# Cross-attention and expert kernel: when the next expert's rows are turned, and which PSUM banks the output tiles use

**Profile.** How to read it: one execution, slowest core, us unless ns; L and a number is a source line. 1 busy time by engine, 2 the same in 40 slices (tenths; PEclk the granted TensorE clock), 3 DMA queues, 4 the chain that set the end, 5 groups by cost and what they waited for, 6 DMA issues and landing times. The chain is left out here.

```text
span 2647.9 us, 31192 instructions
## 1 busy us (share of the span) xinstructions
PE 2515.6 (95%) x11384; PEld 1863.8 (70%) x11384; DVE 1268.3 (48%) x2321; ACT 711.6 (27%) x1089; POOL 799.0 (30%) x766
## 2 busy tenths in 40 slices
PE   7999999999899998999989999989999999999997
PEld 5454545455454545777768779888899788998986
DVE  2144544462636444664543554444545454545544
ACT  0121212122121212122222333333333333333332
POOL 1200111212030301111034443454444545345343
PEclk9999999999999999999999999999999999999998
DMA  4101001010101011141444555454554555455452
GB/s 168 34 16 66 14 32 48 17 64 16 64 17 64 17 64 64 64 141 53 172 131 148 177 159 173 166 172 139 169 174 146 181 168 184 134 171 181 136 193 90
DMA packets 133930, 290.49 MB, mean 110 GB/s; under 512 B 25063, under 2 KB 25063, under 8 KB 131809
## 3 DMA queue, kind: packets, MB, share of 16 engines
q1 hardware_dynamic: 89536, 181.91, 20.1%
q0 software_dynamic: 44320, 107.64, 13.0%
HBM read 233.54 MB, written 77.10 MB: 117 GB/s over the span
## 5 line engine op out<-in xcount | busy, mean ns | idle before, releaser
L63 PE MATMUL ps_exp<-xeT_hi,ew_hi 128*128 x1472 | 501.1, 340 | 18.0 <-DVE yo L1508 11.8
L65 PE MATMUL ps_exp<-xeT_hi,ew_lo 128*128 x1472 | 491.3, 334 | 0.0
L64 PE MATMUL ps_exp<-xeT_lo,ew_hi 128*128 x1472 | 490.7, 333 | 0.0
L316 POOL DMA_INDIRECT xe<-xn,slots x165 | 234.6, 1422 | 485.0 <-PE ps_exp L1377 439.0
L63 PEld LDWEIGHTS ps_exp<-xeT_hi,ew_hi 128*128 128x128 f32 x1472 | 279.3, 190 | 37.4 <-issue 25.5
L65 PEld LDWEIGHTS ps_exp<-xeT_hi,ew_lo 128*128 128x128 f32 x1472 | 278.9, 189 | 13.2
L64 PEld LDWEIGHTS ps_exp<-xeT_lo,ew_hi 128*128 128x128 f32 x1472 | 279.4, 190 | 12.1
L1482 DVE TENSOR_TENSOR gate_e<-ps_exp,sil_e 128x320 f32<-128x320 f32 (+2 forms) x184 | 100.3, 545 | 389.6 <-ACT sil_e L1449 389.6
L269 POOL TENSOR_SCALAR veps<-mv 128x4 f32<-128x4 f32 x32 | 15.1, 471 | 863.1 <-DVE mv L282 863.1
L1449 ACT ACTIVATE sil_e<-ps_exp 128x320 f32<-128x320 f32 (+2 forms) x184 | 88.7, 482 | 657.3 <-PE ps_exp L65 592.7
L850 PE MATMUL ps_att<-V,probsT 128*128 128x512 f32 x544 | 253.7, 609 | 4.5 <-ACT probsT L941 4.1
(11 more groups left out here) (192 smaller groups left out, 3639.8 us busy)
## 6 DMA issues: line engine op xcount, KB each, us to landing
w_raw<-in_L_ffn_w SPq DMA_DIRECT2D x98, 1024.0 KB, 5.3
XN<-in_x SPq DMA_DIRECT2D x8, 1024.0 KB, 5.3
T<-in_x SPq DMA_DIRECT2D x8, 1024.0 KB, 5.2
x<-A SPq DMA_DIRECT2D x8, 1024.0 KB, 4.2
xn<-H SPq DMA_DIRECT2D x8, 1024.0 KB, 4.3
xn2T<-T SPq DMA_DIRECT2D x8, 1024.0 KB, 4.3
xT<-xn2T SPq DMA_DIRECT2D x8, 1024.0 KB, 10.4
x1t<-x SPq DMA_DIRECT2D x8, 1024.0 KB, 6.1
```

Of the source, the lines that this page charges most:

```text
L63: pe.matmul(out, lhsT[0], rhs[0], start=start, stop=False)
L64: pe.matmul(out, lhsT[0], rhs[1], start=False, stop=False)
L65: return pe.matmul(out, lhsT[1], rhs[0], start=False, stop=stop)
L316: pool.indirect_dma_start(out=self.xe[:, t, :], out_offset=None, in_=self.xn_dram, in_offset=bass.IndirectOffsetOnAxis(ap=self.slots[:, e ...
```

**Old kernel.**

| | before |
|---|---|
| median of 3 runs | 2651.99 us (2648.57 to 2654.05) |
| profiled execution, its time | 2649.65 us |
| its span | 2647.9 us |
| TensorE (PE) busy | 2515.6 us (95%) |
| TensorE weight loads (PEld) busy | 1863.8 us (70%) |
| VectorE (DVE) busy | 1268.3 us (48%) |
| GpSimd (POOL) busy | 799.0 us (30%) |
| ScalarE (ACT) busy | 711.6 us (27%) |
| mean granted clock of TensorE | 0.982 of full speed |

**Computes.**

```python
cap = int(1.25 * N * K / E)          # 640 places for each of 32 experts
xe = xp[buf_tok].reshape(E, cap, DIM)          # rows of the tokens of each expert
h = silu(einsum('ecd,edh->ech', xe, w1)) * einsum('ecd,edh->ech', xe, w3)
out = einsum('ech,ehd->ecd', h, w2) * buf_w.reshape(E, cap, 1)
y = zeros((N + 1, DIM)).at[buf_tok].add(out.reshape(E * cap, DIM))[:N]
return (y + z).reshape(shape)          # z: the shared expert
```

**Patch.** Before, block c of the next expert's rows is turned behind the unit (or pair of units) of h that has the same number; now it is turned ahead of it. ScalarE's and VectorE's part of the work moves with it. So that the rows of expert e + 1 can be turned at the start of expert e, the very first expert's rows now have a buffer of their own, `xe[0]`, and all others go through `xe[1]`; the wait of GpSimd ahead of the second gather is gone. The output tiles are made, added and scattered in the order 0 to 4, where before it was 4, 3, 0, 1, 2, and in banks 6, 7, 4, 5, 3; before they were 4, 5, 0, 1, 2 at width 640 and 2, 3, 4, 5 at the others. VectorE splits the next `w3` ahead of the third output tile, where before it did so ahead of the second. TensorE's first wait in an expert is for two output tiles to be read out, where before it was for all but one.

```diff
--- before.py
+++ after.py
@@ -38,8 +38,6 @@
 KB = 1024
 ARENA_KB = 172
 
-LEAVE = [4, 3, 0, 1, 2]
-
 
 class Tally:
 
@@ -120,7 +118,7 @@
              for n, kbs in (("w1", (140, 148)), ("w3", (100, 44)), ("w2", (156, 164)))]
         ahead = FirstExpert(nc, keep, (w1, w3, w2), xn_dram, table, W,
                             raw=[at(f"w_raw{m}", 8 * m, [P, C, D]) for m in range(3)],
-                            xe=at("xe", 24, [P, ST, D]))
+                            xe=[at(f"xe{u}", 24 + 10 * u, [P, ST, D]) for u in range(2)])
         e = {"xT": tuple(at(f"xeT_{part}", kb, [P, 2, C, CAP], F32R) for part, kb in (("hi", 52), ("lo", 72))),
              "sil": at("sil_e", 92, [P, 2, 512]), "gate": at("gate_e", 96, [P, 2, 512]),
              "gs": tuple(at(f"ge_{part}", kb, [P, C, CAP], F32R) for part, kb in (("hi", 108), ("lo", 118))),
@@ -314,7 +312,7 @@
     def gather(self, pool, e):
         for t in range(ST):
             pool.indirect_dma_start(
-                out=self.xe[:, t, :], out_offset=None, in_=self.xn_dram,
+                out=self.xe[min(e, 1)][:, t, :], out_offset=None, in_=self.xn_dram,
                 in_offset=bass.IndirectOffsetOnAxis(ap=self.slots[:, e % E, t, 0:1], axis=0)
             ).then_inc(self.s["gathered"], 16)
 
@@ -1294,7 +1292,7 @@
         s.update(ahead.s)
         gathered, raw_split = s["gathered"], ahead.raw_split
         block = ctx.enter_context(nc.Block())
-        TURN = 6
+        TURN, O_BANKS = 6, (6, 7, 4, 5, 3)
 
         def each_expert(eng, body):
 
@@ -1327,14 +1325,10 @@
             part = width // halves
             return [(hc, slice(h * part, (h + 1) * part)) for hc in range(C) for h in range(halves)]
 
-        def o_banks(width):
-            return [4, 5, 0, 1, 2] if width > 512 else [2, 3, 4, 5]
-
         def tiles_of(width):
 
             tiles = -(-width // P)
-            order = [t for t in LEAVE if t < tiles]
-            return [(n, t, min(P, width - t * P), 1 if n else ST + 1 - tiles) for n, t in enumerate(order)]
+            return [(t, min(P, width - t * P), 1 if t < tiles - 1 else ST - t) for t in range(tiles)]
 
         @block.sync
         def _(sp):
@@ -1346,7 +1340,6 @@
 
         @block.gpsimd
         def _(pool):
-            pool.wait_ge(s["turned"], C)
             ahead.gather(pool, 1)
             pool.wait_ge(shared.s["y_stored"], 16 * B * G)
             pool.memset(yo[:], 0.0).then_inc(s["yo_zeroed"], 1)
@@ -1362,8 +1355,8 @@
                 if e + 2 <= E:
                     pool.wait_ge(s["turned"], C * (e + 2))
                     ahead.gather(pool, e + 2)
-                for n, t in enumerate(LEAVE):
-                    pool.wait_ge(s["o_ready"], ST * (e + 1) + n + 1)
+                for t in range(ST):
+                    pool.wait_ge(s["o_ready"], ST * (e + 1) + t + 1)
                     pool.indirect_dma_start(
                         out=out, out_offset=bass.IndirectOffsetOnAxis(ap=slots[:, e, t, 0:1], axis=0),
                         in_=yo[:, t, :], in_offset=None, bounds_check=N - 1, oob_is_err=False
@@ -1372,7 +1365,7 @@
 
         @block.tensor
         def _(pe):
-            def turn(c, bank):
+            def turn(xe, c, bank):
                 for t in range(ST):
                     mm = pe.transpose(ps[:, bank + t // GT, t % GT * P:(t % GT + 1) * P], xe[:, t, c * P:(c + 1) * P],
                                       ident[:])
@@ -1380,7 +1373,7 @@
 
             pe.wait_ge(gathered, 16 * ST)
             for c in range(C):
-                turn(c, 2 * c)
+                turn(xe[0], c, 2 * c)
 
             def expert(e, width):
                 units = units_of(width)
@@ -1388,9 +1381,12 @@
                 now = bass.ds(e & 1, 1)
                 for n, (hc, cut) in enumerate(units):
                     if n == 0:
-                        pe.wait_ge(s["xT_split"], e * C + C)
-                        pe.wait_ge(s["o_ready"], e * ST + ST - 1)
-                    elif n == 1:
+                        pe.wait_ge(gathered, e * (16 * ST) + 32 * ST)
+                        pe.wait_ge(s["o_ready"], e * ST + 2)
+                    if n % per_turn == 0:
+                        pe.wait_ge(s["xT_split"], e * C + C + n // per_turn)
+                        turn(xe[1], n // per_turn, TURN)
+                    if n == 1:
                         pe.wait_ge(s["o_ready"], e * ST + ST)
                     elif n >= 3:
                         pe.wait_ge(s["gated"], e * (2 * C) + by * (n - 2))
@@ -1403,29 +1399,24 @@
                                         tuple(x[:, now, d, cut].rearrange("p a n -> p (a n)") for x in xT),
                                         d == 0, d == C - 1)
                     mm.then_inc(s["h_made"], by)
-                    if n % per_turn == per_turn - 1:
-                        c = n // per_turn
-                        if c == 0:
-                            pe.wait_ge(gathered, e * (16 * ST) + 32 * ST)
-                        pe.wait_ge(s["xT_split"], e * C + C + c)
-                        turn(c, TURN)
-                banks, tiles = o_banks(width), tiles_of(width)
-
-                def o_part(n, t, rows, hc):
-                    return matmul(pe, ps[0:rows, banks[n], :], tuple(g[:, hc, t * P:t * P + rows] for g in gs),
+                tiles = tiles_of(width)
+
+                def o_part(t, rows, hc):
+                    return matmul(pe, ps[0:rows, O_BANKS[t], :], tuple(g[:, hc, t * P:t * P + rows] for g in gs),
                                   tuple(w[:, hc, :] for w in W[2]), hc == 0, hc == C - 1)
 
                 pe.wait_ge(raw_split[2], e + 1)
+                pe.wait_ge(s["xT_split"], e * C + 2 * C)
                 pe.wait_ge(s["g_split"], e * (2 * C) + 2 * C - 2)
-                for n, t, rows, stands_for in tiles[:2]:
+                for t, rows, stands_for in tiles[:2]:
                     for hc in range(C - 1):
-                        o_part(n, t, rows, hc)
+                        o_part(t, rows, hc)
                 pe.wait_ge(s["g_split"], e * (2 * C) + 2 * C)
-                for n, t, rows, stands_for in tiles[:2]:
-                    o_part(n, t, rows, C - 1).then_inc(s["o_made"], stands_for)
-                for n, t, rows, stands_for in tiles[2:]:
+                for t, rows, stands_for in tiles[:2]:
+                    o_part(t, rows, C - 1).then_inc(s["o_made"], stands_for)
+                for t, rows, stands_for in tiles[2:]:
                     for hc in range(C):
-                        mm = o_part(n, t, rows, hc)
+                        mm = o_part(t, rows, hc)
                     mm.then_inc(s["o_made"], stands_for)
 
             each_expert(pe, expert)
@@ -1443,6 +1434,12 @@
                 following = bass.ds((e + 1) & 1, 1)
                 for n, (hc, cut) in enumerate(units):
                     w = cut.stop - cut.start
+                    if n % per_turn == 0:
+                        c = n // per_turn
+                        act.wait_ge(s["turned"], e * C + C + c + 1)
+                        act.copy(xT[0][:, following, c, :].rearrange("p a n -> p (a n)"),
+                                 ps[:, TURN:TURN + 2, :].rearrange("p k n -> p (k n)")[:, 0:CAP]
+                                 ).then_inc(s["xT_hi"], 1)
                     act.wait_ge(s["h_made"], e * (2 * C) + by * (n + 1))
                     if n >= 2:
                         act.wait_ge(s["gated"], e * (2 * C) + by * (n - 1))
@@ -1451,12 +1448,6 @@
                     act.copy(gs[0][:, hc, cut], gate[:, n % 2, 0:w]).then_inc(s["gate_hi"], by)
                     if n == per_turn:
                         ahead.split_hi(act, e, 2)
-                    if n % per_turn == per_turn - 1:
-                        c = n // per_turn
-                        act.wait_ge(s["turned"], e * C + C + c + 1)
-                        act.copy(xT[0][:, following, c, :].rearrange("p a n -> p (a n)"),
-                                 ps[:, TURN:TURN + 2, :].rearrange("p k n -> p (k n)")[:, 0:CAP]
-                                 ).then_inc(s["xT_hi"], 1)
                 for m in range(2):
                     ahead.split_hi(act, e + 1, m)
 
@@ -1478,6 +1469,13 @@
                 following = bass.ds((e + 1) & 1, 1)
                 for n, (hc, cut) in enumerate(units):
                     w = cut.stop - cut.start
+                    if n % per_turn == 0:
+                        c = n // per_turn
+                        dve.wait_ge(s["xT_hi"], e * C + C + c + 1)
+                        dve.tensor_tensor(xT[1][:, following, c, :].rearrange("p a n -> p (a n)"),
+                                          ps[:, TURN:TURN + 2, :].rearrange("p k n -> p (k n)")[:, 0:CAP],
+                                          xT[0][:, following, c, :].bitcast(F32).rearrange("p a n -> p (a n)"),
+                                          ALU.subtract).then_inc(s["xT_split"], 1)
                     dve.wait_ge(s["silu_made"], e * (2 * C) + by * (n + 1))
```

(17 more changed lines are left out.)

**Estimate beforehand.** The prediction took TensorE to bound the kernel in the stage of the experts, with only its waits to be won. Its terms, 2652.0 - 12.4 + 3.5 + 1, gave about 2644 us, range 2637 to 2653.

**After the run.** The kernel needs nearly the same time, 0.49% less.

| | before | after |
|---|---|---|
| median of 6 runs | 2651.46 us (2648.55 to 2654.05) | 2638.06 us (2636.76 to 2639.60) |
| ratio to before, 95% interval | | 0.9951 (0.9939 to 0.9964) |
| span of the profiled execution | 2647.9 us | 2637.9 us |
| mean granted clock of TensorE | 0.982 | 0.981 |

A forecast was written before the change was run, and what follows sets the result against it.

The forecast's parts named there:

- the 11.8 us of waiting for an output tile go: Start of an expert after a narrow one: TensorE's 7 waits for the second output tile's read-out vanish, minus 11.8 us.
- the 27.4 us of waiting for the turned block's split stay: Third turn in experts 384 or 512 wide: TensorE's 18 waits for the block's split, 27.4 us, remain unchanged.
- the first expert pays 3.5 us: First expert: needs its second gather at once, landing about 1394 where unit 0 began near 1391, plus 3.5 us.
- 1 us for gathers that come late: Other experts' gathers: started and needed one unit earlier, slack about 5 us; plus 1 us for a few late ones.
- The rival in the prediction: Some 8 narrow experts: 7.8 us landings make turn 0 wait about 2.5 us each, plus 20, 2663 us; slower: chance 0.10.

**Why the kernel became faster, and where the prediction was off.**

**The main cause.** VectorE used to split the next expert's `w3` (2.28 us) between reading out the first and the second output tile. After a narrow expert, whose third and last tile keeps TensorE busy for only 2.7 us more, TensorE then stood waiting for the second tile. Moving that split behind the second read ended this wait, 1.9 us at each of 7 experts. With that one edit alone on the old kernel the time ratio was 0.9953 (0.9939 to 0.9968), the full change's is 0.9951; the full change with only that edit undone was back at 1.0007 (0.9997 to 1.0016). Turning the rows ahead of the units, by itself, gave 1.0009 (0.9998 to 1.0020): no gain.

**Predicted: the 11.8 us of waiting for an output tile go, with both tiles read ahead of the split and free banks.** Right in mechanism: the wait is gone. The free banks, which the prediction named as well, are not needed: the old banks with the moved split gave the same time. The size was taken from the waits (11.8 us); by the matmuls' starts the 7 places give 13.4 us, more than the idle time that the table of waits shows (a narrow expert's second phase, up to the next expert, was 10.12 us long and is 8.21). That term was 1.6 us too small.

**Predicted: the 27.4 us of waiting for the turned block's split stay.** Right: 28.1 us, again 18 times. Behind the second unit ScalarE and VectorE split `w2`, and only then the turned block whose banks TensorE needs next; in one narrow expert after the change VectorE's split of `w2` started at 2408.53, the block's at 2410.74, and TensorE turned the next one at 2411.61, 2.04 us late. The turn that waits stands between the third and the fourth unit in both kernels, not between the second and the third as the prediction says; it was the third turn and is the fourth. A reader who took "turned ahead" for an earlier turn would have counted this as the gain.

**Predicted: the first expert pays 3.5 us, as its second gather lands at about 1394 where the first unit of h began near 1391.** The step that missed. It pays 5.0 us. The first turn on the gathered rows came at 1396.56, and the first unit had begun at 1389.84: both ends were off. Against the start of the stage the first matmul of h came after 13.1 us, before after 6.2. Of these 6.9 us, 0.5 is the first turn itself, which stood behind the first unit before, and 1.5 come back in a shorter gap ahead of the second expert (4.3 to 2.8 us between matmuls), for which no run shows a reason.

The prediction let the gather's landing follow its start. With GpSimd's wait put back in the new kernel, the gather started 3.7 us later and TensorE's wait grew by only 0.9 us. From the end of the last issue to TensorE's use the early gather needed 5.6 us and the late one 2.9: the early one ran while 2 MB of weights were loaded (396 GB/s at a DMA share of 1.04). With these loads held back it needed 3.4 us and the wait fell from 8.2 to 5.9 us. In the Trainium skill, "DMA: Bandwidth & Descriptors", section "Issuing engines are not separate DMA queues", transfers started by SyncE and by GpSimd run interleaved on the same 16 DMA engines; the trace agrees with that. The clock has a small part: while TensorE idled, its granted clock was 0.50 (the 1.2 GHz level), and it was 0.51 on average from 1391 to 1401 us. The first turn took 0.97 us up to the next matmul, where before it took 0.46, and the 48 matmuls behind it 8.85 us, where before they took 8.67.

**Predicted: 1 us for gathers that come late.** None came late: in the loop, after the first expert, TensorE never waited for the gathered rows, where before it did so once, for 0.6 us.

**The rival in the prediction, landings of 7.8 us at each narrow expert, 2663 us,** did not occur. The gathers' median from issue to landing after the change was 3.7 us, the longest 7.1.

**The sum.** 8 us were forecast, 13 came in the medians and 10.0 in the profiled executions. By the starts of the matmuls the latter are made up of 13.4 us at the 7 narrow experts and 3.0 us of small gains that the prediction put at nothing (1.0 at the second expert, 1.2 at the nine other experts of 512, 0.8 at those of 640), less 5.0 at the first expert, 0.6 in the first phases of the narrow experts, where the clock fell four times in place of three, and 0.8 by which the stage began later. That the forecast lies so near is in part luck: the gain at the narrow experts was 1.6 us too small and the cost at the first expert 1.5 us too small, and the two cancel.

**What stays open.** The 512-wide experts are 0.25 us shorter in their second phase and most are 0.07 to 0.23 us longer in the first; the kernel with the turns moved alone shows the same 0.25 us, so it comes with the turns, but no run takes it apart. The gap between the first and second expert varied between kernels (2.8 to 6.1 us between matmuls), and nothing here explains it; that a body of another width runs for the first time is not enough, since at the first entry into the 384-wide body the gap was 0.24 us. No run changes the banks or the order of the output tiles alone; together with the turns they gave nothing (1.0007) without the moved split.

**What to carry to other kernels.**

When two stages of TensorE are joined by buffers that another engine must read out, look at what that engine does between two of those reads: a long job that nobody needs yet belongs behind the last read that the next stage needs; here moving it cost nothing that shows in the time. In a change with several parts, undo or apply the smallest part alone first; here a one-line reordering of VectorE carried the whole gain of a rewrite. A rotated schedule (work moved from behind unit n to ahead of unit n) can leave the waits inside a round where they were, as the 28.1 us after 27.4 here, and cost in the first round, as the 5.0 us here, so price that round by itself.

**What the runs showed of the hardware.**

GpSimd's issue of one indirect DMA mostly takes 0.94 to 1.0 us when it is clear of VectorE's splits of the weights, a tensor_tensor with both inputs in SBUF, and up to 3.1 us when it meets one. Before, gathers of `xe` ran at the end of an expert beside these splits and took 1422 ns on average; one unit earlier, clear of them but for one, they take 964 ns, and the scatters, which now meet the splits more often (32 of 160 in place of 11), went from 1081 to 1373 ns. In the timeline of the kernel after, the scatter that starts at 2425.61 takes 2.92 us and ends 0.9 us after the split that began at 2425.35. The Trainium skill, "SBUF — State Buffer", section "Who interferes with whom", says that a VectorE instruction with two inputs in SBUF contends with a GpSimd instruction that reads SBUF; the traces agree, if the issue, whose row numbers lie in SBUF, is taken as such an instruction. The move took 75.6 us off GpSimd's busy time in one group and put 46.8 us on the scatters and 12.5 on the gathers of the output's rows. In the loop, after the first expert, no wait of TensorE names a gather or a scatter, before or after, but for 0.6 us once before.

The granted clock of TensorE can fall to its lower level behind a wait of 2.0 us, and does not each time: in the stretch behind such a wait it was 1.00 in one narrow expert and 0.59 in another, and the latter's first phase was 1.6 us longer. What decides between the two is open.
